# A fused two-layer graph kernel on one core: new order of a group's transposes, its middle tile and a block's last product in pass 1

**Profile.** How to read it: one execution, slowest core, us unless ns; L and a number is a source line. 1 busy time by engine, 2 the same in 40 slices (tenths; PEclk the granted TensorE clock), 3 DMA queues, 4 the chain that set the end, 5 groups by cost and what they waited for, 6 DMA issues and landing times.

```text
span 1613.0 us, 29250 instructions
## 1 busy us (share of the span) xinstructions
PE 1429.1 (89%) x10142; PEld 1303.8 (81%) x10143; DVE 1112.8 (69%) x2955; ACT 564.8 (35%) x989; POOL 1150.7 (71%) x1225
## 2 busy tenths in 40 slices
PE   3589799969996996999699969988999999999996
PEld 2478688858885886888588858878999999999996
DVE  6668768858885887688588858876566345355553
ACT  2245355535553553555355535531101011011010
POOL 7777777777777777777777773527677777777774
PEclk9889999989998999999899989989999999999998
DMA  3355555545555555555455554446556666667561
GB/s 96 103 132 140 136 133 147 154 125 151 150 139 137 142 151 136 132 150 153 126 150 149 141 134 122 136 120 237 174 159 216 226 224 214 197 225 243 168 204 36
DMA packets 161573, 250.39 MB, mean 155 GB/s; under 512 B 54787, under 2 KB 128515, under 8 KB 152204
## 3 DMA queue, kind: packets, MB, share of 16 engines
q1 hardware_dynamic: 111260, 173.90, 31.3%
q0 software_dynamic: 38784, 59.65, 19.9%
q10 hardware_dynamic: 11376, 14.90, 3.1%
HBM read 160.45 MB, written 87.88 MB: 154 GB/s over the span
## 4 chain that ended last, share of the span: by engine, by line
PE 75%; DMA 9%; POOL 5%; issue 4%; ACT 3%; DVE 3%; SPq 1%; DVEq 0%; POOLq 0%; ACTq 0%
PE ps_hid L657 15%; PE ps_xt L685 11%; DMA b_table<-shared 8%; PE ps_win L602 8%; PE ps_xt L762 7%; PE ps_hid L762 6%; PE ps_hid L685 5%; PE ps_xt L629 5%; POOL rows L532 4%; PE ps_hid L654 4%; PE ps_bt L756 4%; PE ps_win L855 4%; PE ps_hid L734 2%; PE ps_xt L734 2%; PE ps_bn L720 1%
## 5 line engine op out<-in xcount | busy, mean ns | idle before, releaser
L532 POOL DMA_INDIRECT rows<-in_x_nat,idx x782 | 742.1, 949 | 241.2 <-issue 236.8
L532 POOL DMA_INDIRECT rows<-x1s_table,idx x398 | 376.4, 946 | 157.6 <-issue 119.2
L657 PE MATMUL ps_hid<-mats,large 128*128 128x192 f32 x1568 | 324.5, 330 | 0.0
L685 PE MATMUL ps_xt<-shared 128*128 128x275 f32 x768 | 218.7, 408 | 95.3 <-ACT shared L992 87.0
L657 PEld LDWEIGHTS ps_hid<-mats,large 128*128 128x128 f32 x1568 | 272.3, 194 | 13.9 <-issue 1.0
L685 PEld LDWEIGHTS ps_xt<-shared 128*128 128x128 f32 x768 | 146.5, 195 | 124.1 <-ACT shared L992 89.1
L951 ACT ACTIVATE large<-ps_hid 128x768 f32<-128x768 f32 x196 | 159.1, 812 | 239.0 <-PE ps_hid L657 236.1
L1330 DVE TENSOR_TENSOR shared<-cell,ps_fix 128x1650 f32<-128x1650 f32 (+3 forms) x136 | 221.8, 1631 | 0.0
L992 ACT ACTIVATE shared<-ps_xt 128x550 f32<-128x550 f32 x192 | 121.1, 631 | 154.9 <-DMA b_table<-shared 95.7
L602 PEld LDWEIGHTS ps_win<-hot,large 128*98 128x98 f32 x1568 | 147.5, 168 | 7.1 <-DVE large L1295 1.6
L602 PE MATMUL ps_win<-hot,large 128*98 128x80 f32 x1568 | 151.5, 250 | 1.5 <-DVE acc L1244 1.5
(11 more groups left out here) (192 smaller groups left out, 1998.1 us busy)
## 6 DMA issues: line engine op xcount, KB each, us to landing
b_table<-shared SPq DMA_DIRECT2D x288, 275.0 KB
large<-b_table SPq DMA_DIRECT2D x72, 1100.0 KB, 5.9
rows<-in_x_nat,idx POOLq DMA_INDIRECT x782
large<-in_edge_t ACTq DMA_DIRECT2D x96, 128.0 KB
rows<-x1s_table,idx POOLq DMA_INDIRECT x398
large<-in_x_t SPq DMA_DIRECT2D x7, 339.5 KB
x_nat<-in_x_nat SPq DMA_DIRECT2D x7, 336.0 KB
x1s_table<-x_nat ACTq DMA_DIRECT2D x45, 48.0 KB
```

What stands on the lines that cost most here:

```text
L532: nc.gpsimd.indirect_dma_start(out=rows[slot][:, k, :], out_offset=None, in_=table, in_offset=bass.IndirectOffsetOnAxis(ap=idx[:, TG * g + ...
L657: mm = nc.tensor.matmul(ps_hid[j][:, HC * q:HC * (q + 1)], feat[u][:, P * m:P * (m + 1)], w1[:, :], start=False, stop=(q == 1))
L685: mm = nc.tensor.matmul(ps_pair[pair][:, m, 0:HW], ring_low[:, r, :], ring_place[:, 2 * r + m, :], start=True, stop=True)
```

**Timings so far.**

- median of 3 runs: 1611.91 us (1608.99 to 1616.42)
- profiled execution, its own time: 1614.76 us
- its span, first to last instruction: 1613.0 us
- mean granted TensorE clock: 0.960
- busy in the span: PE 1429.1 us (89%), DVE 1112.8 (69%), ACT 564.8 (35%), POOL 1150.7 (71%)
- instructions: 29250

**Computes.**

```python
# layer 0, on edges (src, dst)
edge_input = concat([x[src], edge_attr])                       # 128 features
messages = gelu(edge_input @ mW1 + mb1) @ mW2 + mb2
gates = sigmoid(gelu(edge_input @ gW1 + gb1) @ gW2 + gb2)
aggregated = segment_sum(messages * gates, dst)
update = gelu(concat([x, aggregated]) @ uW1 + ub1) @ uW2 + ub2
L0 = layernorm(x + update) * ln_g + ln_b
x = layernorm(x + L0)
# layer 1: GCN with edge weights and self loops
deg = segment_sum(edge_weight, dst) + 1
out = segment_sum((x @ W)[src] * rsqrt(deg)[src] * w * rsqrt(deg)[dst], dst) + b
x = layernorm(x + out)
```

**Patch.** In `step1` of TensorE and of ScalarE the order within a step changes, for all steps from group 2 to group 96:

- The transposes of the next group, and ACT's copy of them, stand between the two halves instead of after the second.
- The middle tile, and ACT's copy of it, stand behind the second half instead of between the halves. It waits for the copied transposes (`s_feat`), since both use `ps_xt`.
- The first tile of the next step waits for the copy of the middle tile of this one.
- `upd_out` of a block, in odd steps, stands at the step's end, behind the last tile.

No instruction is added or taken away on TensorE, ScalarE, VectorE, POOL or SP.

```diff
@@ TensorE, step1
-                                [lambda: agg(b, 1, 2 * b + 3, b - LAST - 1), None, lambda: upd_in(b, 1, *place(b)), lambda: upd_out(b, 1, place(b)[0])])
+                                [lambda: agg(b, 1, 2 * b + 3, b - LAST - 1), None, lambda: upd_in(b, 1, *place(b))])
...
                     mm.then_inc(s_pre, 1)
-                    if more and half == 0:
-                        pe.wait_ge(s_tile_out, FIRST[n] + 1)
+                    last = isinstance(g, int) and g == NG - 1
+                    if half == 0 and not last:
+                        if building:
+                            pe.wait_ge(s_tile_out, FIRST[n] + 1)
+                        transposes(k + (v + 1) // SLOTS, (v + 1) % SLOTS)
+                    if more and half == 1:
+                        if last:
+                            pe.wait_ge(s_tile_out, FIRST[n] + 1)
+                        else:
+                            pe.wait_ge(s_feat, g + 2)
                         tile_cells(FIRST[n] + 1, 0, n, g)
-                    late = more or isinstance(g, int) and g >= NG - 2
-                    if half == late and not (isinstance(g, int) and g == NG - 1):
-                        if building:
-                            pe.wait_ge(s_tile_out, FIRST[n + 1] - 1)
-                        transposes(k + (v + 1) // SLOTS, (v + 1) % SLOTS)
...
                 if building:
                     pe.wait_ge(s_gelu, 2 * g + 2)
                     tile_cells(FIRST[n + 1] - 1, 1, n, g)
+                if u == 1 and b is not None:
+                    upd_out(b, 1, place(b)[0])
 
             def tile_cells(i, pair, n, g):
                 if i == FIRST[n]:
                     pe.wait_ge(s_tile_hot, n + 1)
                     pe.wait_ge(s_feat, g + 1)
+                    wait(pe, s_tile_out, FIRST[n] - 1)
@@ ScalarE, step1
-                    if more and half == 0:
+                    if half == 0 and not (isinstance(g, int) and g == NG - 1):
+                        copy_rows(g + 1, 1 - u)
+                    if more and half == 1:
                         tile_copy(FIRST[n] + 1, 0)
-                    late = more or isinstance(g, int) and g >= NG - 2
-                    if half == late and not (isinstance(g, int) and g == NG - 1):
-                        copy_rows(g + 1, 1 - u)
                     if half == (0 if isinstance(g, int) and g == NG - 1 else u) and not (isinstance(g, int) and g == 0):
                         squash1(g - 1, 1 - u)
```

More of the change, by code:

```diff
@@ L101 @@
 TURNS2, PLACE, PARTS = second_pass()
-assert FIRST[BATCHES] == len(STORED) * TG and not set(EARLY) & set(SITES)
+assert FIRST[BATCHES] == len(STORED) * TG and set(MADE) == {3} and not set(EARLY) & set(SITES)
 assert all(a + b <= HOTS for a, b in zip(TAKES, TAKES[1:]))
```

**Outcome.** Change in run time: -2.8%.

The changed kernel takes 1566.21 us (median of 8 runs, 1562.23 to 1570.19), the kernel before 1612.33 us (8 runs, 1608.34 to 1616.42). The ratio is 0.9716, with a 95% interval of 0.9699 to 0.9733: 46 us faster. The forecast was 1572, the range 1562 to 1593.

What follows compares the result with a forecast made beforehand. DVE and TensorE were taken to share the bound after the change: -39 us for the wait ahead of `upd_out` as DVE limits it, -1 us at the long waits, -40 us from the 1611.9 us median to 1572 us, range 1562 to 1593.

Steps and rivals of the forecast that it cites:

- The wait that goes: TensorE's 46 waits in pass 1 for the block's Gelu ahead of `upd_out`, 39.1 us in all, would vanish.
- Its price: What removing the wait ahead of `upd_out` saves TensorE: 0.98 us per pair of steps, 45 us over 46 pairs.
- What DVE leaves of it: DVE needs 18.30 us per pair against TensorE's 18.05, so with its slack 39 us of the gain remain.
- no idle ahead of the odd steps' gates: Sign of DVE as bound: no DVE idle there from the second pair after a long wait on.
- the sign of the window's waits: Sign of DVE as bound: small TensorE waits at the window line for DVE's `acc1` replace the 46 waits.
- the first rival: TensorE keeps the whole gain because DVE's order has more slack: 46 to 49 us, 1565 us; chance 0.15.
- the three outcomes in my range: DVE and TensorE sharing the bound (0.55), TensorE keeping all, 1565 us (0.15), DVE or ACT taking more, 1590 us (0.18).
- The long waits: TensorE's seven waits at the node loads stay seven; `upd_out` falls into them, saving 6 x 0.22, some 1 us.
- Costed at nothing: Moved transposes, `copy_rows` wait, Gelu, `copy_sums`, first tile and gathers are covered; even step's later tanh costs DVE about 0.1 us at most.
- The rival of the late stores: Stores taking over 8.6 us make ACT, then TensorE, wait in every step: 35 us slower, 1647 us; chance 0.05.
- That the wait only moves: The wait shifts to the last tile or the first half's bank, behind ACT's queue: gain 0, 1612 us; chance 0.06.

Runs made afterwards that it cites:

- e3: The changed kernel with one more one-hot comparison on DVE (0.73 us) in each odd step from group 3 on; 1583.5 us, ratio 0.9838.
- e1: The kernel before with only `upd_out` moved to the end of the odd step, behind the last tile; 1576.6 us, ratio 0.9802.
- e6: e1 with ScalarE's tanh of the gate ahead of the copy of the transposed rows in odd steps; 1566.2 us, ratio 0.9718.
- e7: The changed kernel with ScalarE's tanh of the gate in odd steps ahead of the middle tile's copy; 1566.3 us, ratio 0.9716.
- e9: The changed kernel with ScalarE's tanh of the gate ahead of the copy in both odd and even steps; 1563.2 us, ratio 0.9715.
- e5: The kernel before with node loads from the second chunk on cut into blocks, two small loads per pair of steps; 1552.5 us, ratio 0.9633.
- e4: The changed kernel with node loads from the second chunk on cut into blocks, two small loads per pair of steps; 1552.8 us, ratio 0.9647.

**Why the prediction was right, and where it was not.**

- **The wait that goes: right.** The 46 waits went, and the block's Gelu is early, by 0.7 us where I had said half a microsecond.
- **Its price: nearly.** I took 0.98 us per pair and it is 0.92. `upd_out` costs 0.20, a little below the 0.22 that I gave it, and `upd_in` 0.75 in place of 0.84. The last tile, now behind the one-column product, costs 0.17 more than I had in the sum: 0.98 + 0.02 + 0.09 - 0.17 = 0.92. The estimate by the Trainium skill, "TensorE: Matmul & The Clock Gate", 1.01, is further off; its formula for a matmul alone is stated for bf16, and the products here are float32. The idle alone, 0.85, is too little.
- **What DVE leaves of it: this step failed.** I had DVE at 36.6 us per four steps against 36.1 for TensorE, made it the bound, and took 6 us off for it. DVE's work is 35.7 us, up to 36.3 with pauses (e3 less its addition), and TensorE's is 36.22. The fault is that I took a pair without a listed idle ahead of its gate for a pair without a wait. The 19.08 us of the pair with block rows hold some 0.16 us of waiting for the even step's tanh, which ends at 549.53 for the gate at 549.56 (from odd to even gate it is 5.97 us in the earlier trace rows and 5.81 in the changed kernel), and a pause inside the block rows:

```profile
554.85 0.17 DVE L1281 TENSOR_TENSOR step<-step,rin 128x6 f32<-128x6 f32 x1 [0.37 <-issue]
```

  This pair takes 18.74 us in the changed kernel, and 18.4 in e3 without its addition; the pair with block sums takes 17.3 there, against my 17.51. So the full change is free of DVE but for a few pairs. What a late DVE costs, e1 shows: 36.6 us per four steps, with waits at the window and at the gate. That this is also the 36.6 of my sum is a coincidence, for e1's lies in the phase. One of my signs, no idle ahead of the odd steps' gates, came true without DVE being the bound, so it could not tell the two apart; the sign of the window's waits stayed away.
- **The 1572 is right in part by luck.** The pairs do what the first rival said, TensorE keeps the gain, and I gave it 0.15. Its 1565 us is also nearer to the measured 1566. The forecast was close because the term for DVE was small. (The chances of the three outcomes in my range add up to 0.88 and not 0.89.)
- **The long waits: right in number and place, too small in worth.** `upd_out` falls into them as I said: from the last even step's Gelu ahead of a node load to the issue of the load it is 17.67 us before and 16.54 after, which is the 0.92 of a pair and 0.2 more. But the two pairs around a long wait gain more than that. They take 52.3 us in the mean of twelve (the two profiles of before) and 49.6 in the mean of twenty-four (the changed kernel, e6, e7, e9), 2.7 less where twice 0.92 is 1.8. Over six long waits this is 5 us where I had 1. Of the 0.8 us each, 0.2 are `upd_out`, 0.4 a shorter run from the load's issue to the wait's end, which varies by as much from execution to execution, and 0.2 the work behind the wait, whose cause is open. With 46 x 0.92 = 42.3 us and 1.4 us lost to the pairs above 18.11, that makes 46; the ratio's interval is 2.7 us to either side.
- **Costed at nothing: right, with one exception.** No waits for `copy_rows`, for the Gelu of a half or for stores appeared. The even step's tanh, which I gave 0.1 us at most, is what makes the few pairs of 18.2 and more (e9 against e7), up to 0.4 us longer.
- **The rival of the late stores** did not come: still seven waits. **That the wait only moves**, neither.
- **What I did not see** is that the gain hangs on the long waits. I had noted that POOL ends its gathers 68 us ahead, and did not ask who had let it get there. With the long waits spread away (e5), TensorE's order in a step buys nothing.

**What to carry to other kernels.**

An engine with no idle in a view is not for that reason full: add a little work to it (e3) and read its rate where it binds, from the shortest period and not from one taken at will, before making it a cap in a sum. When an edit moves one small operation on an in-order engine, ask whose start it shifts: here the start of a tanh decided 14 us of 46 (e1 against e6). And before polishing the order within a step, look for rare, long waits of one kind; taking six of these seven away gave 59 us alone and made the polish worthless.

**What the runs showed of the hardware.**

From the issue of a 340 KB load on SP's queue (97 rows), with a 336 KB load behind it, to the end of the wait for the store of 275 KB behind both it was 22 us (21.1 to 23.3), in 7 of 7 cases in each profile; the 97 rows' packets alone start over 16 to 18 us of it, and the wait ended 2.7 to 3.2 us after the last. The same bytes in loads of about 48 KB (e4, e5) delayed no store enough to be waited for. A gather of 128 rows of 384 bytes costs POOL 0.94 us and 0.30 us to the next, so a group of eight needs 10.0 us, in all these kernels. A product with one column ahead of a 128-row tile makes that tile 0.16 to 0.17 us longer (1.13 us, against 0.96 behind `upd_out` and 0.97 behind a window).
